# A routed-expert kernel on one core: gathers released by transposes, and a small write on GpSimd between gathers

## The chip, the cores and the metric

One core of one Trainium2 chip. The time is that of one execution on the device, in microseconds (us). Engines are called TensorE (PE, with its weight loads PEld), VectorE (DVE), ScalarE (ACT), GpSimd (POOL) and SyncE (SP).

## What is computed

The input is x of 4 x 512 tokens of 256 numbers. It is normalised row by row, and three things are added up:

```python
x = x + attn(xn, W_q, W_kv, W_o) + ffn(xn, shared experts, routed experts, router)
# attn: q and kv by head (16 of 16 numbers), Fourier transform, each divided by its norm,
#   kv summed over time (cumsum), product, inverse transform, times W_o
# ffn: 2 shared experts on every token, and 32 routed experts of 256 -> 176 -> 256,
#   of which each token takes its top 6, weighted by renormalised softmax probabilities
```

## The kernel before

The program has a start, a loop over blocks (written out, not a hardware loop) and a tail.

The start (to about 72 us) loads x and weights, computes the router, and sorts the 12288 pairs of token and expert into 127 blocks (NBLK) of 128 rows that each belong to one expert. `token_of` holds the token of each row of each block; `row_of` holds, for every token, the six rows of `y_dram` in which its experts' results will lie. The normalised tokens are written to `xs_dram`, each as fp16 high and low parts with its 32 gates.

In the loop each block passes these stations, in this order:

- GpSimd issues a gather (L449), an indirect DMA of 128 rows from `xs_dram` into one of XRING = 13 buffers `xg`. Some of these lie in tile XR and some in TR.
- TensorE transposes the block (L1020, semaphore `s_T`), VectorE copies it to SBUF (L807, `s_X`).
- TensorE does the first layer (L1044, 12 matmuls), ScalarE bias and ReLU (L570), VectorE the fp16 high and low parts (L812, L816).
- TensorE does the second layer (L1061, 6 matmuls), ScalarE scales the rows by their gates (L580, semaphore `s_Y`), and SyncE stores 128 KB to `y_dram` (L404).

TensorE's order is written out by `pipeline`: in step n it does the second layer of block n - 3, the first layer of block n and the transposes of block n + 3. ScalarE does the rows of block n - 3 and the ReLU of block n. All engines run through their own lists and meet at semaphores only.

GpSimd may issue the gather of block `blk` once its buffer is free, that is once `s_Y` says that block blk - 13 has passed L580. For the first 13 blocks, whose buffers are free from the start, a wait on `s_X` with AHEAD = 3 keeps gathers 4 to 12 from being issued at once.

In the tail GpSimd issues 96 gathers (L460): for each of 16 token tiles six gathers of 128 rows of 256 fp32 numbers from `y_dram`. There are four sets of six buffers, so the gathers of tile t wait (`s_sum`) until VectorE has added the rows of tile t - 4. Meanwhile the attention and the shared experts are computed, batch by batch (four batches): TensorE does `spectra` (L1089), `shared_units` (L1103), `norms` (L1115, semaphore `s_nm`), `spread` (L1124, `s_ex`) and `second_layers` (L1143, `s_o`); ScalarE does L603, L605, the square root L610, L618, L630 and others; VectorE runs the additions of gathered rows (L899) and of the rest (L902) with the steps of the attention of the next batch (L835 to L878) between them.

Of the kernel before, what the change touches and what calls it, by code (L numbers as in the profile page):

```python
# [25 lines left out]
F32, F16, I32, U16, U8 = mybir.dt.float32, mybir.dt.float16, mybir.dt.int32, mybir.dt.uint16, mybir.dt.uint8  # L26

P = 128
# [15 lines left out]
TOPK = 6  # L44
# [32 lines left out]
def build(nc, a, out):  # L77
# [6 lines left out]
    with ctx:  # L84
        def sb(name, shape, dt):
            return ctx.enter_context(nc.sbuf_tensor(name, shape, dt))

        def sem(name):
            return ctx.enter_context(nc.semaphore(name))
# [111 lines left out]
        std, rstd, rstd1, t16a, t16b = (sb(n, [P, NT], F32) for n in ("std", "rstd", "rstd1", "t16a", "t16b"))  # L201
        rwc = sb("rwc", [P, KD, E], F32)
        warm = sb("warm", [P, 1], F32)
        gates = sb("gates", [P, NT, E], F32)
        m8 = sb("m8", [P, NT, 8], F32)
        cnt, nblk, cum, first = (sb(n, [P, E], F32) for n in ("cnt", "nblk", "cum", "first"))
# [46 lines left out]
        s_lists = sem("s_lists")  # L253
        s_bias = sem("s_bias")
        s_hold = sem("s_hold")

        s_g = [sem(f"s_g{r}") for r in range(XRING)]


        s_T, s_X, s_H, s_R, s_C, s_S, s_L, s_Y = (sem("s_" + n) for n in "TXHRCSLY")  # L260
# [13 lines left out]
        s_o = sem("s_o")  # L274
        s_out = sem("s_out")

        AHEAD = 3
        PIECES = NT // 2
        PIECE_AT = [56 + 7 * n for n in range(PIECES)]
        XT_AT = [6 + 8 * g for g in range(B)]  # L280
# [16 lines left out]
        def rows_added(b, tt):  # L297

            return added(b - (tt < LATE), "rows", (tt - LATE) % TB, TOPK - 1)
# [17 lines left out]
        def high_done(step):  # L317

            return 4 * min(step + 1, POOL_STEPS) + 2 * max(0, step + 1 - POOL_STEPS)

        def stored(r):

            return 16 * len(range(r, NBLK, RING))
# [14 lines left out]
        def split(step):  # L338

            raw = [raw_first(step), raw_second(step)]  # L340
            if step == NW - 1:
                return [(raw[0], cut(W1, step * G1, G1 // 2, F16), cut(W1, step * G1 + G1 // 2, G1 // 2, F16)),
                        (raw[1], w2sh, w2sl)]
            both = [cut(W1, step * G1, G1, F16).rearrange("p (e s n) -> p e s n", e=GS, s=2),
                    cut(W2, step * G2, G2, F16, rows=HC).rearrange("p (e s n) -> p e s n", e=GS, s=2)]
            return [(r.rearrange("p (e n) -> p e n", e=GS), w[:, :, 0, :], w[:, :, 1, :]) for r, w in zip(raw, both)]
# [25 lines left out]
        with nc.Block() as block:  # L372
# [43 lines left out]
            @block.gpsimd  # L416
            def _(eng):

                eng.wait_ge(s_log, 1)
                eng.memset(again, 1.0).then_inc(s_again, 1)  # L420
                eng.wait_ge(s_again, 1)
                eng.memset(again.rearrange("p (e t) -> p e t", e=E)[:, :, 0], 0.0).then_inc(s_again, 1)

                for g in range(B):
                    t = slice(g * TB, (g + 1) * TB)
                    eng.wait_ge(s_xh, g + 1)
                    eng.tensor_tensor(xs[:, t, 1, :], xn[:, t, :], xs[:, t, 0, :], ALU.subtract).then_inc(s_xs, TB)
                def low(step):
                    eng.wait_ge(s_wh, high_done(step))
                    for raw, w_hi, w_lo in split(step):  # L430
                        eng.tensor_tensor(w_lo, raw, w_hi, ALU.subtract).then_inc(s_wp, 1)

                eng.wait_ge(s_exp, 2)
                eng.tensor_tensor(gates[:, :, :], prb[:, :, :], mask, ALU.mult).then_inc(s_prod, 1)
                for step in range(POOL_STEPS):
                    low(step)
                eng.wait_ge(s_rcp, 1)
                eng.tensor_tensor(gates[:, :, :], gates[:, :, :], t16b[:, :].unsqueeze(2).to_broadcast([P, NT, E]),
                                  ALU.mult).then_inc(s_gates, 1)

                eng.wait_ge(s_lists, 2)
                eng.wait_ge(s_xsd, 16)
                eng.wait_ge(s_gd, 16)
                for blk in range(NBLK):
                    if blk >= XRING:
                        eng.wait_ge(s_Y, blk - XRING + 1)
                    elif blk > AHEAD:
                        eng.wait_ge(s_X, blk - AHEAD)
                    eng.indirect_dma_start(  # L449
                        out=xg[blk % XRING].bitcast(U16), out_offset=None, in_=xs_dram,  # L450
                        in_offset=bass.IndirectOffsetOnAxis(ap=token_of[:, blk:blk + 1], axis=0)).then_inc(s_g[blk % XRING], 16)

                for r in range(RING):
                    eng.wait_ge(s_yd[r], stored(r))
                eng.wait_ge(s_L, NBLK)
                for t in range(NT):
                    r = t % ROWS
                    eng.wait_ge(s_sum, rows_added(t // ROWS - 1, r))
                    for k in range(TOPK):
                        eng.indirect_dma_start(  # L460
                            out=rows[r][k], out_offset=None, in_=y_dram,
                            in_offset=bass.IndirectOffsetOnAxis(ap=row_of[:, t, k:k + 1], axis=0)).then_inc(s_r[r], 16)

            @block.scalar
            def _(eng):
# [778 lines left out]
```

## Time and profile before

| what | value |
|---|---|
| median of 3 runs | 531.06 us |
| lowest and highest | 526.02 and 537.28 us |
| the profiled execution | 530.64 us |
| its span, first to last instruction | 528.8 us |
| mean granted TensorE clock, share of full | 0.839 |
| loop, first to last gather of tokens | 72.4 to 310.3 us |
| tail, first gather of results to the end | 328.7 to 528.8 us |

The profiled execution is a run of its own. Its span leaves out 1.8 us that its time has, and its time is 0.4 us under the median. In rows of a timeline the number in brackets is how long the engine sat idle before the instruction, and what ended that; "issue" means that the profile shows nothing it waited for, and "remote" that it shows a semaphore but no instruction that just set it.

### The profile page before, as it was taken

The numbers are of one execution on the slowest core, as the hardware profiler recorded it, in microseconds if no ns is written. First come the engines' busy times: TensorE is split into PE (matmuls) and PEld (weight loads), VectorE is DVE, ScalarE is ACT, GpSimd is POOL, SyncE is SP. The second block draws the span as 40 slices with busy tenths as digits, with TensorE's granted clock in tenths as the row PEclk, the third lists the DMA queues.
The fourth block names the chain that finished last, engine by engine and source line by source line (L and its number), as shares of the span: only waits on it lengthen the run. The fifth ranks groups of instructions, "written<-read, shape, count | busy, mean of one in ns | idle before, by whom it ended". The sixth has DMA issues, their size and how long they took to land.

```text
span 528.8 us, 11012 instructions
## 1 busy us (share of the span) xinstructions
PE 379.8 (72%) x3670; PEld 294.3 (56%) x3670; DVE 318.0 (60%) x811; ACT 233.2 (44%) x552; POOL 251.4 (48%) x239
## 2 busy tenths in 40 slices
PE   5832847697989988899998899500793976991247
PEld 4421526496888777888787786300472453570124
DVE  3899987598956466566555573100873742970393
ACT  3673765478746555445444566101441402520110
POOL 0274044665555455555455421775464473687300
PEclk9956557889999999999999999755687765987579
DMA  8999823476775455555454444632122131323201
GB/s 244 287 245 315 279 81 83 136 179 178 191 184 169 135 162 148 161 159 148 142 163 143 143 136 144 205 105 84 31 81 79 50 113 51 96 80 101 78 21 40
DMA packets 53737, 73.63 MB, mean 139 GB/s; under 512 B 17461, under 2 KB 42071, under 8 KB 53687
## 3 DMA queue, kind: packets, MB, share of 16 engines
q1 hardware_dynamic: 37984, 38.78, 24.4%
q0 software_dynamic: 10704, 31.32, 21.2%
q10 hardware_dynamic: 4999, 2.88, 1.9%
q8 instruction: 30, 0.49, 0.4%
q14 instruction: 20, 0.16, 0.1%
HBM read 49.75 MB, written 21.10 MB: 134 GB/s over the span
## 4 chain that ended last, share of the span: by engine, by line
PE 50%; issue 18%; DVE 17%; another core or an unknown queue 7%; ACT 4%; DMA 1%; DVEq 1%; ACTq 0%
PE ps L1044 15%; PE ps L1061 14%; PE ps L1143 5%; PE ps L1020 4%; PE ps L1089 3%; DVE W L899 3%; DVE W L788 2%; PE ps L1008 2%; DVE XR L693 2%; PE ps L1103 2%; PE ps L1115 2%; ACT TR L570 2%; DVE TR L816 1%; PE ps L940 1%
## 5 line engine op out<-in xcount | busy, mean ns | idle before, releaser
L449 POOL DMA_INDIRECT XR<-xs_dram,token_of x100 | 101.9, 1019 | 107.5 <-ACT XR L580 63.6
L1061 PE MATMUL ps<-W,TR 88*128 x762 | 109.0, 274 | 15.7 <-issue 9.9
L1044 PE MATMUL ps<-TR,W 128*88 128x128 f16 x1524 | 109.7, 222 | 6.0 <-issue 3.7
L570 ACT ACTIVATE TR<-ps,b1s 88x128 f32<-88x128 f32 x254 | 78.8, 365 | 79.6 <-PE ps L1044 73.8
L1044 PEld LDWEIGHTS ps<-TR,W 128*88 x1524 | 101.6, 122 | 11.8 <-issue 5.3
L460 POOL DMA_INDIRECT W<-y_dram,row_of x56 | 63.9, 1141 | 60.7 <-DVE W L899 26.8
L807 DVE COPY TR<-ps 128x512 f16<-128x512 f16 x127 | 52.8, 416 | 62.1 <-PE ps L1020 46.4
L1061 PEld LDWEIGHTS ps<-W,TR 88*128 88x128 f16 x762 | 68.2, 98 | 32.3 <-issue 20.9
L816 DVE TENSOR_TENSOR TR<-TR 88x256 f16<-88x256 f32 x127 | 53.8, 424 | 4.4
L580 ACT ACTIVATE XR<-ps,XR 128x256 f32<-128x256 f32 x100 | 47.3, 473 | 19.7 <-PE ps L1061 15.3
L1143 PE MATMUL ps<-bwh,W 128*128 128x256 f16 x96 | 24.7, 334 | 38.3 <-DVE W L902 29.8
L1020 PE MATMUL ps<-ch,XR 128*128 128x128 f16 x400 | 40.5, 223 | 13.0 <-DVE TR L807 5.7
L812 DVE CAST TR<-TR 88x256 f16<-88x256 f32 x127 | 36.5, 287 | 12.7 <-ACT TR L570 12.6
L449 POOL DMA_INDIRECT TR<-xs_dram,token_of x27 | 27.1, 1004 | 21.1 <-ACT XR L580 13.8
L1143 PEld LDWEIGHTS ps<-bwh,W 128*128 (+1 forms) x96 | 11.6, 121 | 44.0 <-issue 32.1
L1020 PEld LDWEIGHTS ps<-ch,XR 128*128 128x128 f16 x400 | 27.1, 100 | 15.3 <-issue 13.9
L899 DVE TENSOR_TENSOR W<-W 128x256 f32<-128x256 f32 (+1 forms) x56 | 23.0, 410 | 18.6 <-DMA W<-y_dram,row_of 17.6
L1124 PE MATMUL ps<-cf,W 128*128 128x128 f32 x32 | 5.3, 317 | 35.9 <-ACT W L630 35.9
L1143 PE MATMUL ps<-W 128*128 128x256 f16 (+1 forms) x144 | 24.1, 317 | 7.0 <-issue 7.0
L849 DVE TENSOR_TENSOR TR<-W,ps 128x1024 f32<-128x1024 f32 x4 | 4.9, 1221 | 38.9 <-remote 34.9
L477 ACT ACTIVATE W<-W 128x704 f16<-128x704 f32 (+1 forms) x30 | 26.2, 917 | 4.6 <-DVE W L788 4.5
L460 POOL DMA_INDIRECT GR<-y_dram,row_of x24 | 23.9, 994 | 8.9 <-issue 7.0
(152 smaller groups left out, 575.8 us busy)
## 6 DMA issues: line engine op xcount, KB each, us to landing
y_dram<-XR SPq DMA_DIRECT2D x127, 128.0 KB
W<-in_w SPq DMA_DIRECT2D x30, 352.0 KB
XR<-in_x SPq DMA_DIRECT2D x4, 512.0 KB, 7.7
xs_dram<-SR ACTq DMA_DIRECT2D x1, 2048.0 KB, 29.6
W<-in_x SPq DMA_DIRECT2D x1, 2048.0 KB
out<-W SPq DMA_DIRECT2D x16, 128.0 KB
XR<-xs_dram,token_of POOLq DMA_INDIRECT x100
GR<-in_w SPq DMA_DIRECT2D x3, 352.0 KB, 17.4
```

The source lines that it names most:

```text
L449: eng.indirect_dma_start(out=xg[blk % XRING].bitcast(U16), out_offset=None, in_=xs_dram, in_offset=bass.IndirectOffsetOnAxis(ap=token_of[: ...
L460: eng.indirect_dma_start(out=rows[r][k], out_offset=None, in_=y_dram, in_offset=bass.IndirectOffsetOnAxis(ap=row_of[:, t, k:k + 1], axis=0 ...
L570: eng.activation(h32[:, r, m, :], ps_h[blk % 3][:, m * P:(m + 1) * P], ACT.Relu, bias=bias[m], scale=1.0 / SC).then_inc(s_R, 1)
L580: eng.activation(yb[:, slot, :], ps_y[blk % 3], ACT.Copy, scale=share).then_inc(s_Y, 1)
L807: eng.tensor_copy(xgT[:, blk % RING, :, :].rearrange("p c s -> p (c s)"), ps_x[blk % 2]).then_inc(s_X, 1)
L812: eng.tensor_copy(h_hi[:, blk % RING, :, :], h32[:, blk % RING, :, :]).then_inc(s_C, 1)
L816: eng.tensor_tensor(h_lo[:, blk % RING, :, :], h32[:, blk % RING, :, :], h_hi[:, blk % RING, :, :], ALU.subtract).then_inc(s_S, 1)
L899: ins = eng.tensor_tensor(tile, rows[slot][k[0]], tile, ALU.add)
L1020: ins = eng.transpose(ps_x[blk % 2][:, c * P:(c + 1) * P], xg[r][:, c * P:(c + 1) * P], ident16)
L1044: ins = eng.matmul(ps_h[blk % 3][:, m * P:(m + 1) * P], w1[m, k, part], xgT[:, r, x_part, :], start=(j == 0), stop=(j == 3 * KD - 1))
L1061: ins = eng.matmul(ps_y[blk % 3], h[:, r, m, :], w2[m, part], start=(j == 0), stop=(j == 5))
L1143: ins = eng.matmul(ps[4 + tt % 2][:, 0:D], lhs, rhs, start=(j == 0), stop=(j == len(parts) - 1))
```

## The change

Two things are changed.

In the loop the gather of block `blk`, for every block from 5 on, waits on `s_T` until the transposes of block blk - 5 are done. The wait on `s_Y` for the buffer stays for blocks from 13 on. The first five gathers are free, where before it was four. The wait on `s_X` is gone.

In the tail GpSimd writes zeros to a new tile `pause` of 128 x 32 fp32 following every second gather (k = 1, 3, 5 of each token tile), 48 times in all. Nothing reads the tile. Each write but the first is preceded by a wait until the one before it has finished.

```diff
+        pause = sb("pause", [P, 32], F32)
...
+        s_pause = sem("s_pause")
...
-        AHEAD = 3
+        AHEAD = 4
...
                 for blk in range(NBLK):
                     if blk >= XRING:
                         eng.wait_ge(s_Y, blk - XRING + 1)
-                    elif blk > AHEAD:
-                        eng.wait_ge(s_X, blk - AHEAD)
+                    if blk > AHEAD:
+                        eng.wait_ge(s_T, blk - AHEAD)
                     eng.indirect_dma_start(
...
                         eng.indirect_dma_start(
                             out=rows[r][k], out_offset=None, in_=y_dram,
                             in_offset=bass.IndirectOffsetOnAxis(ap=row_of[:, t, k:k + 1], axis=0)).then_inc(s_r[r], 16)
+                        if k % 2 == 1:
+                            if t or k > 1:
+                                eng.wait_ge(s_pause, TOPK // 2 * t + k // 2)
+                            eng.memset(pause[:, :], 0.0).then_inc(s_pause, 1)
```

## Rows read from the trace of the kernel before

**Rows 1.** The page, the chain that ended last: its shares by engine.
```profile
PE 50%; issue 18%; DVE 17%; another core or an unknown queue 7%; ACT 4%; DMA 1%; DVEq 1%; ACTq 0%
```

**Rows 2.** Busy time by stretch: PE, PEld, DVE, ACT, POOL, clock, DMA share, GB/s.
```profile
150.00:310.00 160.00, 144.74 (x1906) 128.44 (x1907) 94.15 (x276) 84.17 (x263) 83.10 (x86) 1.00 0.53 154
325.00:529.00 204.00, 117.34 (x669) 73.31 (x666) 94.19 (x188) 46.42 (x82) 102.92 (x96) 0.73 0.28 85
```

**Rows 3.** Timeline of TensorE behind the last token gather: start, length, group.
```profile
313.40 0.84 PE L1044 MATMUL ps<-TR,W 128*88 128x128 f16 x12
...
314.95 0.84 PE L1044 MATMUL ps<-TR,W 128*88 128x128 f16 x12
```

**Rows 4.** Timeline of all engines in the loop, one stop.
```profile
251.44 0.95 POOL L449 DMA_INDIRECT XR<-xs_dram,token_of  x1 [0.31 <-issue]
...
253.19 0.61 PE L1061 MATMUL ps<-W,TR 88*128 x4 [0.44 <-issue]
253.24 0.62 ACT L570 ACTIVATE TR<-ps,b1s 88x128 f32<-88x128 f32 x2 [2.70 <-PE ps L1044]
...
254.49 0.97 POOL L449 DMA_INDIRECT XR<-xs_dram,token_of  x1 [2.10 <-ACT XR L580]
```

**Rows 5.** Timeline of GpSimd, then of TensorE, from 94 to 106 us.
```profile
94.71 1.08 POOL L449 DMA_INDIRECT TR<-xs_dram,token_of  x1 [0.30 <-issue]
...
102.95 0.94 POOL L449 DMA_INDIRECT XR<-xs_dram,token_of  x1 [0.30 <-issue]
...
100.07 0.33 PE L1044 MATMUL ps<-TR,W 128*88 128x128 f16 x3 [0.41 <-issue]
```

**Rows 6.** Timeline in the tail: four places at which several engines stop.
```profile
333.92 3.64 PE L1115 MATMUL ps<-cf,TR 128*128 128x16 f32 x32
...
365.03 0.95 POOL L460 DMA_INDIRECT W<-y_dram,row_of  x1 [0.30 <-issue]
367.69 1.28 ACT L610 ACT_TABLE_LOAD   x1 [34.47 <-issue]
...
396.69 1.10 PE L1124 MATMUL ps<-cf,W 128*128 128x128 f32 x8
...
405.87 1.22 DVE L849 TENSOR_TENSOR TR<-W,ps 128x1024 f32<-128x1024 f32 x1 [11.58 <-remote]
...
424.99 5.05 PE L1115 MATMUL ps<-cf,TR 128*128 128x16 f32 x32
...
443.54 0.28 ACT L610 ACTIVATE sv<-ps 128x128 f32<-128x128 f32 x1 [20.52 <-remote]
...
474.89 1.09 PE L1124 MATMUL ps<-cf,W 128*128 128x128 f32 x8
...
493.69 0.95 POOL L460 DMA_INDIRECT W<-y_dram,row_of  x1 [0.30 <-issue]
497.11 1.22 DVE L849 TENSOR_TENSOR TR<-W,ps 128x1024 f32<-128x1024 f32 x1 [23.28 <-remote]
```

**Rows 7.** Groups by line, GpSimd: busy us, mean ns, idle time before.
```profile
L460 POOL DMA_INDIRECT W<-y_dram,row_of x56 | 63.9, 1141 | 60.7 <-DVE W L899 26.8 <-DMA y_dram<-XR 18.3 <-issue 15.5
...
L422 POOL MEMSET TR<- 128x32 f16 x1 | 0.4, 407 | 0.1
...
L1237 POOL MEMSET const-float32-0.0<- 128x1 f32 x1 | 0.1, 99 | 0.3 <-issue 0.3
```

**Rows 8.** Timeline of the first token gather and the first transposes.
```profile
72.44 1.12 POOL L449 DMA_INDIRECT XR<-xs_dram,token_of  x1 [19.71 <-DVE token_of L782]
...
75.55 0.58 PE L1020 MATMUL ps<-ch,XR 128*128 128x128 f16 x4 [4.11 <-DMA XR<-xs_dram,token_of]
```

**Rows 9.** The chain that ended last, in order of time, its end.
```profile
518.49 0.43 DVE W L899
519.06 0.43 DVE W L899
...
520.44 5.29 PE ps L1143 x42
```

## The prediction, made before the changed kernel was run

> **What bounds the kernel now.** I read the chain that ended last first. Half of it is TensorE, and a quarter is "issue" or an unknown queue, so time in which no work of an engine is named [rows 1]. The busy time by stretch says where that lies: from 150 to 310 us TensorE is busy nearly all the time at full clock, from 325 us to the end it is busy 117 of 204 us at a mean clock of 0.73, and no other engine is above 103 [rows 2]. So the loop is bound by TensorE, and the tail by waits. The next view is the timeline, once for each.
>
> In the loop a block costs TensorE 1.555 us when nothing disturbs it: the first layers of two blocks start at 313.40 and 314.95, behind the last token gather [rows 3]. Between 150 and 310 us there are 86 gathers, so 86 blocks in 160 us, which is 1.86 us a block [rows 2]. The missing 0.305 us x 86 = 26 us is not spread evenly. It comes in stops. In the one shown, GpSimd issues its third gather in a row with 0.3 us between them; TensorE halts inside the second layer with nothing that it waits for, ScalarE and VectorE have waited 2.7 and 2.3 us for it, and all go on together at 253.2 us, 0.8 us after GpSimd ended its run at 252.39 [rows 4]. Then three blocks' worth of `s_Y` comes in quick succession, releases three gathers back to back, and the next stop follows. From 94.7 to 103.9 us GpSimd issues eight in a row, because from block 13 on the wait is on buffers that were free long ago. TensorE then crawls, three matmuls for each gather [rows 5].
>
> The tail shows the same at a larger size. Four times TensorE has ended the group that others wait for, and they start only after GpSimd's run of gathers is over: the norms end at 337.56 and ScalarE goes on at 367.69, 1.7 us after the last gather of that run; `spread` ends at 397.79 and VectorE goes on at 405.87; norms 430.04 and 443.54; `spread` 475.98 and 497.11, again 2.5 us after a last gather [rows 6]. That is 30.1 + 8.1 + 13.5 + 21.1 = 72.8 us. I read these as one mechanism: while GpSimd issues gathers back to back, TensorE's signals, and at last its instructions, are held up, until GpSimd is still for about a microsecond. The profile does not name it; it only shows the order of events each time.
>
> **The Trainium skill speaks against this reading.** "SBUF — State Buffer", section "Who interferes with whom", says that TensorE and ScalarE never wait for another engine's ports and that only VectorE and GpSimd share a pair. Rows 6 show TensorE's followers held for 73 us beside GpSimd's runs, so at most the cause is not a port of SBUF. By that rule alone both parts would be mere delays of GpSimd; this is the slower rival below.
>
> **The change part by part.**
>
> *The loop's release.* Nothing is added but a wait on another semaphore. In TensorE's order the transposes of block n - 5 are in step n - 8 and the second layer of block n - 13, from which `s_Y` comes, in step n - 10. So the new wait is the later one by two steps, and the gather comes once per 1.555 us, when TensorE has got so far. A gather takes 0.95 us and 0.3 us to the next [rows 4], so there is 0.6 us between two instead of 0.3 us, and no run forms unless a stop has made one. TensorE, the engine that is held, now paces the engine that holds it. What this is worth: between nothing and all of the 26 us in 150 to 310 us. I take half, 13 us, because no row shows a steady pace of 1.555 us, and 0.6 us is less than the 0.8 us after which the engines went on. The run of eight cannot happen any more. Around it (97 to 106 us) the blocks took about 6 us more than at 1.555 us each, and I take 5 us. Together 18 us, with ends 0 and 36.
>
> What stands behind the new wait on GpSimd's queue is only the next gathers. TensorE waits for them: a gather is released five steps, 5 x 1.555 = 7.8 us, ahead of its transposes. From the start of the first gather to the first transposes are 3.1 us, with the issue in it [rows 8]. 4.7 us are left, so I cost the shorter lead at nothing; beyond 7.8 us each microsecond of landing would be one on TensorE. At the start gathers 4 to 6 are released earlier than before, up to seven in a row. TensorE there waits for VectorE's weight splits, which hides a stop, and by the burst of eight it would cost up to 5 us otherwise.
>
> *The writes in the tail.* They add 48 instructions to GpSimd. The own wait is on a write two gathers back and so is met. The nearest rows of a write are 0.10 us for one element a partition and 0.41 us for 32 of 2 bytes [rows 7]. With the gap to the next instruction I bound the cost by 0.1 and 0.7 us and take 0.35, near the second row without its stride. 48 x 0.35 = 17 us on GpSimd. What they may give: after each pair of gathers GpSimd's gap is not 0.3 but some 0.65 us, and no run is longer than two. Runs of two in the loop were not followed by a stop, runs of three nearly always.
>
> If the four holds end, the tail would be 72.8 us shorter by TensorE's and VectorE's chain. But then GpSimd is late next. It is busy 102.9 us with 96 gathers [rows 2], and with 96 x 0.30 us between them [rows 6] and the 17 us of writes this is 149 us. From 328.7 us that ends at 477 us, where now the last gather ends at 494.6. Behind it come the landing, 2.0 us from the end of the issue [rows 8], six additions at 0.57 us and the last second layers with the store, 8.4 us from 520.44 to 528.8 [rows 9]: 14 us, against 34 us now, since the attention of the last batch has then been done. The end is 491 us, and the gain 38 us. Its ends are a loss of 10 us (the writes lengthen the holds: 72.8 / 1.25 = 58 gathers lie in them, so 29 writes x 0.35) and a gain of 55 us (writes of 0.1 us and fewer gathers that VectorE delays).
>
> **The sum.** 528.8 us of span - 18 - 38 = 472.8 us, and 1.8 us around the span: 475 us. The profiled execution is 0.4 us under the median of 531.06, so nothing is to be added for that.
>
> **The rivals.**
>
> *The writes are too short to end the holds, the loop gains.* For: 0.65 us is below the 0.8 us of rows 4 and far below the 1.7 and 2.5 us of rows 6. Against: the hold sets in only after several gathers, so something fills up, and a somewhat slower pace may keep it from filling. 530.6 - 18 + 10 = 523 us.
>
> *The tail gains, the loop doesn't*, because one gather every 1.555 us holds TensorE as much as three in 3.7 us and a pause: 530.6 - 38 = 493 us. Halves of both would give some 505 us.
>
> *Slower.* The holds have another cause and GpSimd's runs only accompany them, or the gaps must be longer than either part makes them. Then the writes lengthen GpSimd's runs by 0.35 us a pair and the engines wait for their ends: +10 us, up to +17 us if GpSimd's last gather decides throughout, and the earlier gathers at the start cost up to 5 us. 530.6 + 13 = 544 us. It decides if the gap that ends a hold is longer than 0.3 us plus the write. For it: 58 gaps of 0.3 us ended none of the four holds. By the skill's rule above, the time would be this one too.
>
> *The change doesn't do what it says* only if the `s_T` wait were met already when `s_Y` comes, which the order of steps excludes while TensorE isn't ahead of ScalarE by more than two blocks; it would be the case of 493 us.
>
> **How the numbers follow.** Both parts work: 0.50, at 475 us, its own range 455 to 495. Writes too short: 0.15, at 523. Tail only: 0.10, at 493. Halves: 0.08, at 505. Slower: 0.17, at 544. The range from 455 to 530 leaves out the slower case and a little below. A change of 2% is 10.6 us, about what a measurement here can tell from none, as three runs spread over 11 us. Under 520.4 us fall the first, third and fourth case and a small part of the second: 0.70. Within 2%: the rest of the second and the mildest of the slower: 0.15. Above 541.7 us: 0.15.
>
> **What the changed profile would show.** Token gathers no longer in threes at 1.25 us but one in some 1.6 us, with their idle time ended by L1020; no run of eight at 94 us; blocks in 150 to 310 us under 1.75 us each; the loop's last gather before 295 us. In the tail no wait of ScalarE or VectorE on TensorE over 5 us while L1115 and L1124 have long ended, GpSimd at a pace of about 2.85 us a pair, and the end 10 to 15 us behind the last gather. The prediction is wrong if the holds stand in the tail (the writes are too short), if L1020 waits for gathers (the lead is), or if the write takes over 0.7 us.

## The result and the profile after

The changed kernel takes 521.07 us (median of ten runs), the kernel before 531.23 us beside it: a ratio of 0.980 with a 95% interval of 0.976 to 0.985. Medians are of all runs; ratios leave out runs over 1.5% above the fastest of their kernel (one at 899 us here), a table below says "no ratio" where too few others were left, and the profiles of "start only" and of "224 after each, loop and tail" are of such slower runs. 475 us was predicted. The profiled execution took 522.17 us, with a span of 520.4 us and a mean clock of 0.823.

Where the 8.4 us of span went: the first gather of the tail comes at 315.04 us instead of 328.7 us, 13.7 us earlier, and from there to the end it takes 205.3 us instead of 200.1 us, 5.2 us more. So the loop gained and the tail did not.

*The loop.* First the timeline of GpSimd alone, from 96 us, where eight gathers in a row were issued before [rows 5]; then TensorE in the same place; then one stop at 154 us, of several engines.

```profile
96.13 1.03 POOL L451 DMA_INDIRECT XR<-xs_dram,token_of  x1 [1.22 <-PE ps L1026]
97.47 0.95 POOL L451 DMA_INDIRECT XR<-xs_dram,token_of  x1 [0.30 <-issue]
99.01 0.95 POOL L451 DMA_INDIRECT XR<-xs_dram,token_of  x1 [0.59 <-issue]
101.45 0.96 POOL L451 DMA_INDIRECT XR<-xs_dram,token_of  x1 [1.49 <-PE ps L1026]
...
100.59 0.84 PE L1050 MATMUL ps<-TR,W 128*88 128x128 f16 x12
...
102.14 0.84 PE L1050 MATMUL ps<-TR,W 128*88 128x128 f16 x12
...
154.22 1.16 POOL L451 DMA_INDIRECT XR<-xs_dram,token_of  x1 [0.43 <-issue]
...
155.70 0.22 PE L1050 MATMUL ps<-TR,W 128*88 128x128 f16 x1 [0.34 <-issue]
...
155.82 0.62 ACT L576 ACTIVATE TR<-ps,b1s 88x128 f32<-88x128 f32 x2 [0.34 <-remote]
155.88 0.42 DVE L813 COPY TR<-ps 128x512 f16<-128x512 f16 x1 [1.33 <-remote]
```

Of the waits that end before a token gather 29 are now ended by the transposes (L1026), as the change says; 20 are still ended by ScalarE's rows (L586, the buffer), where before 46 were. The run of eight is gone, and two first layers there stand 1.55 us apart, where TensorE crawled before. But pairs and triples at 0.3 us still form, and the stop at 154 us is of the old kind: the twelfth matmul of a first layer comes 0.34 us late, just after the gather ended at 155.38, and ScalarE and VectorE go on with it. By counts over the whole loop: runs of three or more gathers (starts less than 1.35 us apart) fell from 19 to 4, and the pace from gather 30 to gather 126 went from 1.869 to 1.784 us a block. One profile's pace scatters: the ten kernels below whose loop is the same as here have 1.765 to 1.826 us, and the one whose loop is that of before has 1.895.

*The tail.* Busy time by stretch (PE, PEld, DVE, ACT, POOL, clock, DMA share, GB/s), beside [rows 2], and GpSimd's groups by line, beside [rows 7].

```profile
325.00:521.00 196.00, 115.24 (x596) 70.50 (x596) 94.34 (x188) 41.44 (x73) 101.02 (x132) 0.67 0.24 71
```

```profile
L462 POOL DMA_INDIRECT W<-y_dram,row_of x56 | 63.0, 1125 | 55.9 <-DVE W L905 28.4 <-DMA y_dram<-XR 15.2 <-issue 12.3
...
L468 POOL MEMSET pause<- 128x32 f32 x48 | 6.8, 142 | 0.0
```

48 writes, 0.142 us each, and no idle time before them. How they sit between the gathers shows in the timeline of GpSimd from the first gather of the tail:

```profile
315.04 0.95 POOL L462 DMA_INDIRECT W<-y_dram,row_of  x1 [15.15 <-DMA y_dram<-XR]
316.29 0.95 POOL L462 DMA_INDIRECT W<-y_dram,row_of  x1 [0.31 <-issue]
317.24 0.14 POOL L468 MEMSET pause<- 128x32 f32 x1
317.54 0.95 POOL L462 DMA_INDIRECT W<-y_dram,row_of  x1 [0.17 <-issue]
318.80 0.95 POOL L462 DMA_INDIRECT W<-y_dram,row_of  x1 [0.30 <-issue]
```

The write starts the moment the gather ends, and the next gather starts 0.17 us behind the write. From 317.24 to 317.54 are 0.30 us, just what lies between two gathers without a write (317.54 to 318.80 is 0.95 + 0.31). The write fills the gap that was there anyway and adds nothing to it. And so the four holds of [rows 6] (a hold is the time by which a group's follower starts late although TensorE has ended the group) stand nearly as they were:

```profile
320.29 3.64 PE L1121 MATMUL ps<-cf,TR 128*128 128x16 f32 x32
...
352.38 0.14 POOL L468 MEMSET pause<- 128x32 f32 x1
353.98 1.28 ACT L616 ACT_TABLE_LOAD   x1 [34.38 <-remote]
...
385.73 1.09 PE L1130 MATMUL ps<-cf,W 128*128 128x128 f32 x8
...
392.24 1.22 DVE L855 TENSOR_TENSOR TR<-W,ps 128x1024 f32<-128x1024 f32 x1 [11.71 <-remote]
...
410.96 5.43 PE L1121 MATMUL ps<-cf,TR 128*128 128x16 f32 x32
...
430.01 0.28 ACT L616 ACTIVATE sv<-ps 128x128 f32<-128x128 f32 x1 [21.03 <-remote]
...
466.60 0.54 PE L1130 MATMUL ps<-cf,W 128*128 128x128 f32 x3 [0.45 <-issue]
...
482.86 0.15 POOL L468 MEMSET pause<- 128x32 f32 x1
486.58 1.22 DVE L855 TENSOR_TENSOR TR<-W,ps 128x1024 f32<-128x1024 f32 x1 [24.61 <-remote]
```

The first hold is 353.98 - 323.93 = 30.0 us (30.1 before), the others 5.4, 13.6 and 19.5 us, 68.5 us in all against 72.8 us. Each ends 1.6 to 3.7 us after the end of the last issue of a run. The trace's record of semaphore updates says on which side the delay lies: the updates that the four followers wait for stand 29.9, 5.3, 13.5 and 19.3 us behind the end of TensorE's last matmul, and each follower starts 0.1 us after its update; for the groups that nothing held the update comes 0.01 to 0.02 us after the end. So TensorE's signal is late, and not ScalarE or VectorE (the ends of matmuls are modelled in the profile). By the record of DMA packets the four updates come 0.0, 0.5, 1.5 and 2.1 us after the last packet of the run's last gather, so the holds last until the transfers are over too. The loading of instructions doesn't end them: no packet of the instruction queues starts in the 8 us before any of the four ends. TensorE's own matmuls crawl in such a stretch, one in 1.4 to 2.1 us beside one gather in 1.26 us:

```profile
420.51 0.37 PE L1149 MATMUL ps<-bwh,W 128*128 128x256 f16 x1 [1.76 <-issue]
420.95 0.95 POOL L462 DMA_INDIRECT GR<-y_dram,row_of  x1 [0.30 <-issue]
...
422.65 0.37 PE L1149 MATMUL ps<-W 128*128 128x256 f16 x1 [1.77 <-issue]
...
424.09 0.37 PE L1149 MATMUL ps<-W 128*128 128x256 f16 x1 [1.07 <-issue]
```

The chain that ended last, in order of time, has in it the first hold, up to the late update at 353.87, and a stretch of 24.5 us up to the end of the last hold, both with no engine's work in them and no releaser that the profile can name (the chain of before has 23.15 us at the latter place):

```profile
319.60 34.27 another core or an unknown queue
359.74 1.97 PE ps L1130 x8
...
461.98 24.53 another core or an unknown queue x2
502.53 14.77 PE ps L1149 x84
```

### The profile page after: what moved, and what is told of

Read it like the earlier page. It is cut to its first block, busy times and chain, and to the rows that moved or that the text cites. A ratio compares the mean times of both kernels' runs of the same rounds, so it can differ in the third digit from the quotient of the medians.

```text
span 520.4 us, 11174 instructions
## 1 busy us (share of the span) xinstructions
PE 383.8 (74%) x3670; PEld 298.2 (57%) x3670; DVE 317.7 (61%) x811; ACT 233.8 (45%) x552; POOL 262.7 (50%) x287
## 4 chain that ended last, share of the span: by engine, by line
PE 51%; DVE 14%; another core or an unknown queue 14%; issue 10%; ACT 5%; DMA 5%; POOL 1%; DVEq 1%; ACTq 0%; POOLq 0%
PE ps L1050 15%; PE ps L1067 13%; PE ps L1149 7%; PE ps L1026 5%; PE ps L1095 3%; DMA xs_dram<-XR 3%; PE ps L1109 2%; DVE XR L699 2%; PE ps L1121 2%; ACT TR L576 2%; DVE W L905 1%; DVE W L794 1%; ACT W L483 1%; PE ps L946 1%
## 5 line engine op out<-in xcount | busy, mean ns | idle before, releaser
L451 POOL DMA_INDIRECT XR<-xs_dram,token_of x100 | 106.6, 1066 | 94.9 <-PE ps L1026 30.3
L1067 PE MATMUL ps<-W,TR 88*128 x762 | 104.2, 272 | 7.3 <-DVE TR L822 4.7
L586 ACT ACTIVATE XR<-ps,XR 128x256 f32<-128x256 f32 x100 | 47.3, 473 | 39.8 <-PE ps L1067 36.8
L822 DVE TENSOR_TENSOR TR<-TR 88x256 f16<-88x256 f32 x127 | 53.5, 422 | 4.4
L1149 PE MATMUL ps<-bwh,W 128*128 128x256 f16 x96 | 26.7, 351 | 32.2 <-DVE W L908 22.9
L1026 PE MATMUL ps<-ch,XR 128*128 128x128 f16 x400 | 40.0, 222 | 12.5 <-DMA XR<-xs_dram,token_of 9.0
L1026 PEld LDWEIGHTS ps<-ch,XR 128*128 128x128 f16 x400 | 26.6, 99 | 16.2 <-issue 12.9
L1130 PE MATMUL ps<-cf,W 128*128 128x128 f32 x32 | 6.7, 355 | 37.5 <-ACT W L636 35.8
L1149 PE MATMUL ps<-W 128*128 128x256 f16 (+1 forms) x144 | 27.4, 349 | 7.0 <-issue 7.0
## 6 DMA issues: line engine op xcount, KB each, us to landing
xs_dram<-SR ACTq DMA_DIRECT2D x1, 2048.0 KB, 30.1
```

The source lines that it names most:

```text
L451: eng.indirect_dma_start(out=xg[blk % XRING].bitcast(U16), out_offset=None, in_=xs_dram, in_offset=bass.IndirectOffsetOnAxis(ap=token_of[: ...
L586: eng.activation(yb[:, slot, :], ps_y[blk % 3], ACT.Copy, scale=share).then_inc(s_Y, 1)
L822: eng.tensor_tensor(h_lo[:, blk % RING, :, :], h32[:, blk % RING, :, :], h_hi[:, blk % RING, :, :], ALU.subtract).then_inc(s_S, 1)
L1026: ins = eng.transpose(ps_x[blk % 2][:, c * P:(c + 1) * P], xg[r][:, c * P:(c + 1) * P], ident16)
L1067: ins = eng.matmul(ps_y[blk % 3], h[:, r, m, :], w2[m, part], start=(j == 0), stop=(j == 5))
L1149: ins = eng.matmul(ps[4 + tt % 2][:, 0:D], lhs, rhs, start=(j == 0), stop=(j == len(parts) - 1))
```

## The experiments

The theory after the result: T1, GpSimd's gathers issued at 0.3 us gaps hold TensorE's signals, and the write failed only because it hid in the gap; a longer one works. Rivals: T2, the holds have another cause (transfers, landings, VectorE) and no pause of GpSimd ends them; T3, in the loop the same. In the tables "holds" is the sum of the holds over all eight groups (norms and `spread` of four batches, as which of them are held differs between profiles), "tail" the time from the first gather of results to the end, both of the one profiled execution; the kernel before has 72.8 us of holds. The ratio is against the kernel before on the same chip beside it, with its 95% interval.

**The two parts apart.**

```diff
 # loop only: without the tile, its semaphore and
-                            eng.memset(pause[:, :], 0.0).then_inc(s_pause, 1)
 # writes only: the loop of before, with its AHEAD = 3
-                    if blk > AHEAD:
-                        eng.wait_ge(s_T, blk - AHEAD)
+                    elif blk > AHEAD:
+                        eng.wait_ge(s_X, blk - AHEAD)
```

> The changed kernel without the 48 writes: only the loop's release is changed. Theory A (the writes do nothing, because a write of 0.14 us falls into the 0.3 us that GpSimd leaves between two gathers anyway: a pair of gathers takes 2.51 us with it and 2.50 without): the time is that of the changed kernel within 0.5%, 518 to 522 us, the tail's holds stay near 69 us and the tail near 205 us. Rival B (the writes end part of the holds, or lengthen them): the time moves by 3 us or more, to 515 or 525 us.

> The kernel before with only the 48 writes added in the tail. Theory A: 531 us as before within 0.5%; the whole gain of the change comes from the loop. Rival B (the writes carry part of the gain of 10 us): 526 us or less.

| | us | ratio | holds | tail |
|---|---|---|---|---|
| loop only | 520.35 | 0.984 (0.974 to 0.994) | 50.0 | 196.1 |
| writes only | 533.88 | 1.007 (1.001 to 1.013) | 61.8 | 199.0 |

The loop's release carries the whole gain of the change within the intervals, 8.7 us of 529.08 by the medians. The writes alone are at best worth nothing, although the holds come out smaller in both profiles than in the changed kernel's. The sums differ by 3 to 23 us between profiles whose tails have the same code (72.8 and 50.0 without writes, 68.5, 61.8 and 71.3 with them), and the profile of "loop only" is its fastest run, 514.87 us; a difference of that size in one profile shows no effect of an edit.

**A longer write, and a wait in its place.**

```diff
-        pause = sb("pause", [P, 32], F32)
+        pause = sb("pause", [P, 768], F32)
 # the other kernel: no writes; ahead of each token tile's six gathers
+                    if t:
+                        eng.wait_ge(s_r[(t - 1) % ROWS], 16 * TOPK * ((t - 1) // ROWS + 1))
```

> The changed kernel with a tile of 768 instead of 32 numbers a partition, so each write lasts some 0.8 to 0.9 us and GpSimd stands about 1.1 us between two pairs of gathers. Theory H (runs of gathers at 0.3 us distance hold TensorE's signals, and a stillness of about 1 us ends a hold): the holds behind norms and spread fall from 69 us to under 15 us; GpSimd becomes the bound, 132 + 48 x 0.8 = 170 us for its gathers, the last ends at 485 us, the time is 495 to 505 us. Rival C (the holds have another cause, the runs only accompany them): the holds stay and grow by the slower pace, 535 to 550 us.

> The changed kernel without writes; instead GpSimd waits before each token tile's six gathers until the six of the tile before have landed, so it stands about 2 us after every six gathers and has nothing in flight then. Theory H: no hold outlasts a run of six, 7.5 us; the holds fall from 69 to under 25 us, and GpSimd needs 16 x 9.7 = 155 us for its gathers, so the time is 485 to 500 us. Rival C: the holds stay tied to something else and the tail gets longer by up to 15 x 2 = 30 us, 530 to 550 us.

| | us | ratio | holds | tail |
|---|---|---|---|---|
| write of 768 | 491.86 | 0.932 (0.922 to 0.941) | about 0 | 173.8 |
| wait for the landing | 501.06 | 0.947 (0.937 to 0.957) | about 1 | 185.1 |

GpSimd in the tail with the write of 768, then ScalarE's square root and VectorE's first step behind `spread`:

```profile
316.16 0.95 POOL L462 DMA_INDIRECT W<-y_dram,row_of  x1 [0.30 <-issue]
...
317.11 0.75 POOL L468 MEMSET pause<- 128x768 f32 x1
...
318.03 0.95 POOL L462 DMA_INDIRECT W<-y_dram,row_of  x1 [0.17 <-issue]
...
323.94 1.28 ACT L616 ACT_TABLE_LOAD   x1 [4.46 <-issue]
...
340.36 1.22 DVE L855 TENSOR_TENSOR TR<-W,ps 128x1024 f32<-128x1024 f32 x1 [1.80 <-PE ps L1130]
```

One number changed, the width of a tile that nobody reads. The write still starts at once behind the gather, but it is longer than the gap: 0.92 us between two gathers instead of 0.30. ScalarE goes on 0.1 us after the norms, not 30 us after. All four holds are gone, and by the ratios 26 us with them (0.980 - 0.932, of 531). T2 falls, as a pause of GpSimd does end the holds. The second kernel has no write at all; it stops GpSimd after each six gathers in another way, and its holds go too. So it is the pause and not the write that works. Both kernels also space out the transfers of the gathers, and the second lets them all land, so neither says whether the issues or the transfers hold TensorE's signals. 495 to 505 us were expected of the first and 485 to 500 us of the second; the holds did what was expected, the times lie just outside. The second is 9 us slower than the kernel with the writes, with a tail 11 us longer.

The busy time from 315 to 480 us, first of the changed kernel, then of the one with the write of 768:

```profile
315.00:480.00 165.00, 102.73 (x528) 62.76 (x525) 71.26 (x141) 41.40 (x74) 106.64 (x140) 0.68 0.31 92
```

```profile
315.00:480.00 165.00, 103.78 (x617) 68.13 (x616) 93.85 (x186) 45.55 (x80) 136.70 (x144) 0.78 0.33 98
```

In the same 165 us VectorE gets through 186 operations instead of 141, and TensorE through 617 matmuls instead of 528 in about the same busy time: its mean granted clock is 0.78 there instead of 0.68, where in the changed kernel the engine had stood idle or crawled for up to 36 us at a time.

**How long must the gap be?** After every second gather, sizes between; then the same after every gather, and 768 after every third.

```diff
+        pause = sb("pause", [P, 224], F32)        # another: [P, 448]
 # after every gather, [P, 224]; others: [P, 32], [P, 320]
-                        if k % 2 == 1:
-                            if t or k > 1:
-                                eng.wait_ge(s_pause, TOPK // 2 * t + k // 2)
+                        if t or k:
+                            eng.wait_ge(s_pause, TOPK * t + k)
 # after every third, [P, 768]
+                        if k % 3 == 2:
```

> The changed kernel with writes of 224 numbers a partition in the tail. From the writes measured, 0.14 us for 32 and 0.75 us for 768, it lasts 0.30 us, and GpSimd is without a gather for 0.47 us between two pairs, against 0.31 us in the changed kernel and 0.92 us with 768. If the holds end gradually with the share of time that GpSimd is still: holds near 35 us, 500 to 510 us. If a threshold near the 0.8 us seen in the loop decides: holds near 60 us as in the changed kernel, 518 to 526 us. If any stillness above 0.31 us suffices: holds under 10 us and, as GpSimd is faster than with 768, 480 to 488 us.

> The same with 448 numbers: the write lasts 0.49 us, GpSimd is without a gather for 0.65 us between two pairs, the very gap that the prediction took for the 32 numbers. If that gap is enough, the prediction failed only in the size of the gap: holds under 10 us, 480 to 490 us. If it isn't (threshold at 0.8 us), the mechanism of the tail was over-rated as well: holds over 40 us, 510 us or more.

> The changed kernel with a write of 224 numbers (0.30 us) following every gather of the tail: GpSimd is without a gather for 0.47 us behind each one, 1.42 us from gather to gather. The share of time without a gather is 0.33, as with 448 numbers following every second (493 us), the longest gap is 0.47 us, as with 224 following every second (510 us). If the share decides: 488 to 497 us. If the longest gap decides: 505 to 515 us.

> The changed kernel with writes of 768 numbers (0.75 us) following every third gather of the tail instead of every second: runs of three, GpSimd's 16 fewer writes end its last gather 10 us earlier. If runs of three are still short enough: holds under 15 us, 482 to 489 us. If not: holds of 20 us or more and 492 to 500 us.

> The changed kernel with its write of 32 numbers (0.14 us) following every gather of the tail instead of every second. If stillness of GpSimd is what counts, nothing changes, since such a write falls into the 0.31 us between two gathers: 518 to 522 us, holds of 50 us or more. If an instruction other than a gather is what ends a hold: under 500 us as with the writes of 224 following each gather.

> The kernel with writes of 224 following every gather of the tail once more, beside the next one. The tail of the last experiment was the same, instruction by instruction, and took 188 us instead of 166. If 0.47 us behind each gather is simply near the point at which holds set in, this one lies anywhere between 480 and 500 us; if it is well above it, 479 to 485 us again.

> The same with 320 numbers: the write lasts 0.38 us, 0.55 us without a gather behind each one, 1.50 us from gather to gather, so GpSimd's 96 gathers take 8 us more than with 224. If 0.47 us was near the edge: holds under 3 us in every run, 486 to 492 us with little scatter. If it was not: 8 us slower than the repeated 224 throughout.

| numbers a partition, after | write | gap behind it | us | ratio | holds | tail |
|---|---|---|---|---|---|---|
| 32, every gather | 0.14 | 0.31 | 525.92 | 0.997 (0.989 to 1.005) | 73.7 | 208.4 |
| 32, every second (the change) | 0.14 | 0.30 | 521.07 | 0.980 (0.976 to 0.985) | 68.5 | 205.3 |
| 224, every second | 0.30 | 0.47 | 509.83 | no ratio | 22 | 188.8 |
| 448, every second | 0.49 | 0.65 | 493.13 | 0.925 (0.917 to 0.933) | 27 | 171.9 |
| 768, every second | 0.75 | 0.92 | 491.86 | 0.932 (0.922 to 0.941) | 0 | 173.8 |
| 768, every third | 0.75 | 0.92 | 483.53 | 0.920 (0.912 to 0.928) | 1 | 170.2 |
| 224, every gather | 0.30 | 0.47 | 481.08 | 0.919 (0.911 to 0.928) | 8 | 165.5 |
| the same again | 0.30 | 0.47 | 484.92 | 0.918 (0.912 to 0.924) | 10 | 168.2 |
| 320, every gather | 0.38 | 0.55 | 485.60 | 0.921 (0.915 to 0.927) | 0 | 167.0 |

GpSimd with 224 after every gather, and ScalarE there; then the same with 32:

```profile
315.29 0.30 POOL L467 MEMSET pause<- 128x224 f32 x1
315.75 0.95 POOL L462 DMA_INDIRECT W<-y_dram,row_of  x1 [0.17 <-issue]
...
323.77 1.28 ACT L615 ACT_TABLE_LOAD   x1 [4.88 <-PE ps L1120]
```

```profile
319.17 0.14 POOL L467 MEMSET pause<- 128x32 f32 x1
319.48 0.95 POOL L462 DMA_INDIRECT W<-y_dram,row_of  x1 [0.17 <-issue]
...
360.74 1.28 ACT L615 ACT_TABLE_LOAD   x1 [37.95 <-remote]
```

Twice as many writes of the original size do nothing: the gap stays 0.31 us, the first hold is even longer. The same number of writes that stretch the gap by 0.16 us take nearly all the holds away. The edge for gaps at every gather lies between 0.31 and 0.47 us, as far as these profiles go. For 32 after every gather 518 to 522 us were expected, a little too low. For 224 after every gather the record has 488 to 497 or 505 to 515 us, by which of two rules decides, the share of time without a gather or the longest gap; 481.08 us is under both, so neither rule holds.

For gaps at every second gather it is not sharp: with 224 and 448 the holds sum to 22 and 27 us, and yet the tails are 17 and 33 us shorter than the changed kernel's (the runs with 224 lie between 504 and 516 us, and the profile is of the fastest). The holds are thus not all that is lost; TensorE's crawl between them goes as well, and the sum of the holds in one profile is a rough measure. What is best is no longer the longest pause: with few holds GpSimd is the bound. With 448 or 768 after every second, 768 after every third and 224 or 320 after each it never waits between its first and last gather of the tail, where it waited 37 us in the changed kernel. 224 after each gather (96 x 0.17 = 16 us of added gaps) and 768 after every third (32 x 0.62 = 20 us) come out 1% under 768 after every second (48 x 0.62 = 30 us), with intervals that overlap. 320 after each adds 8 us of gaps to 224 and was expected to take 8 us more; it took 0.7 us more, and its gathers were shorter, 1.04 us on average against 1.10 us. The three fastest versions can't be told apart by their intervals.

**The loop.** The release for the start only, then writes in the loop as well, then a loop with no gathers beyond the first thirteen.

```diff
 # the start only
-                    if blk > AHEAD:
+                    if AHEAD < blk < 26:
 # tail of 768, loop: 384 after every second gather (the tail's waits on s_pause count these too)
+                    if blk % 2 == 1:
+                        if blk > 1:
+                            eng.wait_ge(s_pause, blk // 2)
+                        eng.memset(pause[:, 0:384], 0.0).then_inc(s_pause, 1)
 # tail of 768, loop: 224 after each (another: 224 after each in the tail too)
+                    if blk:
+                        eng.wait_ge(s_pause, blk)
+                    eng.memset(pause[:, 0:224], 0.0).then_inc(s_pause, 1)
 # tail of 768, loop without gathers
-                for blk in range(NBLK):
+                for blk in range(XRING):
...
-                    eng.wait_ge(s_g[r], 16 * (blk // XRING + 1))
+                    eng.wait_ge(s_g[r], 16)
```

> The changed kernel with the wait on the transposes for blocks 5 to 25 alone; from block 26 on the gathers are released by the buffers (ScalarE's rows), as before. If the loop's gain is the run of eight gathers at block 13 alone: 520 us as the changed kernel, the last token gather 298 to 302 us. If the steady pace carries two thirds of it (1.87 us a block before, 1.78 to 1.81 after, over 96 blocks): 526 to 529 us, the last token gather at 305 to 308 us and again some 15 runs of three.

> The kernel with writes of 768 in the tail, and in the loop a write of 384 numbers (0.43 us) following every second token gather, so a pair takes 2.8 us, less than the 3.11 us of two undisturbed blocks. If stillness of GpSimd is what TensorE lacks in the loop as in the tail: the pace falls from 1.80 to under 1.68 us a block and the time from 492 to 475 to 482 us. If the stops in the loop have another cause (or GpSimd becomes the bound after each one): 490 to 495 us and a pace of 1.80.

> Tail with writes of 768 as the best so far; in the loop a write of 224 numbers (0.30 us) following every token gather, so two gathers are at least 1.42 us apart. If what is left of the loop's stops (1.78 us a block against 1.555) comes from gathers at 1.25 us distance, the pace falls under 1.70 and the time to 480 to 485 us; if not, 490 to 494 us.

> Tail with writes of 768; in the loop only the first 13 token gathers are issued, and all later blocks compute on what these left in the buffers, so the results are of other tokens. It leaves out 114 gathers of 147 KB. If gathers are the cause of all stops in the loop: 1.56 to 1.60 us a block, and 492 less 20 to 25 us is 467 to 472 us. If a part of the stops is of another origin (stores, loading of instructions): above 1.65 us a block and 475 us or more.

> A write of 224 numbers (0.30 us) following every gather, in the loop and in the tail: the two best parts together. If they add up (tail 481 us with it, loop 4 us less than with the plain release): 475 to 479 us. If the loop's writes give nothing beside the faster tail: 480 to 483 us.

| | us | ratio | pace, us a block | runs of 3 or more |
|---|---|---|---|---|
| before | | | 1.869 | 19 |
| the change | 521.07 | 0.980 (0.976 to 0.985) | 1.784 | 4 |
| start only | 532.96 | 1.002 (0.997 to 1.006) | 1.903 | 21 |
| tail of 768 alone | 491.86 | 0.932 (0.922 to 0.941) | 1.810 | 2 |
| and 384 after every second | 490.71 | 0.925 (0.918 to 0.932) | 1.779 | 0 |
| and 224 after each | 487.59 | 0.930 (0.922 to 0.937) | 1.750 | 0 |
| no gathers | 469.38 | 0.895 (0.888 to 0.901) | 1.58 (first layers) | |
| 224 after each, loop and tail | 503.62 | no ratio | 1.796 | 0 |

The release for the start alone gives nothing in the time, where 526 to 529 us were expected. At block 26, where the wait changes back to the buffers, and those have been free for long, six gathers stand in a row, the one at 120.33 us and five behind it, in place of the eight:

```profile
122.10 0.95 POOL L451 DMA_INDIRECT XR<-xs_dram,token_of  x1 [0.30 <-issue]
123.35 1.23 POOL L451 DMA_INDIRECT XR<-xs_dram,token_of  x1 [0.30 <-issue]
...
127.37 0.94 POOL L451 DMA_INDIRECT XR<-xs_dram,token_of  x1 [0.30 <-issue]
```

It doesn't take back all that was saved: from the first token gather to gather 40 this profile has 71.4 us, the kernel before 74.9 us and the changed one 72.0 us. Of the 3.6 us ahead of the kernel before 2.5 us are left at gather 126, and behind the loop the scatter between profiles is larger than that.

Then what the loop would be worth in full. The kernel without gathers computes blocks 13 and on from rows that earlier blocks left in the buffers, so its output is wrong; it serves for its time alone. TensorE in its loop:

```profile
200.79 0.83 PE L1048 MATMUL ps<-TR,W 128*88 128x128 f16 x12
...
202.34 0.84 PE L1048 MATMUL ps<-TR,W 128*88 128x128 f16 x12
...
203.89 0.84 PE L1048 MATMUL ps<-TR,W 128*88 128x128 f16 x12
```

1.55 us a block, the price of [rows 3]; over 150 to 280 us it is 1.58 us on average, counted by first layers, with TensorE busy 129.5 of 130 us. So nearly all stops are due to the gathers, be it to their issue or to their transfers, which this run takes away together. But spacing them out recovers nothing that shows. With 384 after every second gather there are no runs of three at all, and the pace is still 1.779 us, within the 1.765 to 1.826 us of the kernels with the plain release; the ratios agree (0.925 against 0.932, with intervals that overlap), and the 475 to 482 us or the pace under 1.68 us that spacing should have given are missed. One place of that kernel, where two gathers are enough:

```profile
199.25 0.95 POOL L451 DMA_INDIRECT XR<-xs_dram,token_of  x1 [0.16 <-issue]
...
199.39 0.86 PE L1053 MATMUL ps<-TR,W 128*88 128x128 f16 x12
...
200.51 0.95 POOL L451 DMA_INDIRECT XR<-xs_dram,token_of  x1 [0.30 <-issue]
...
201.40 0.62 ACT L579 ACTIVATE TR<-ps,b1s 88x128 f32<-88x128 f32 x2 [1.41 <-PE ps L1053]
```

The first layer ends at 200.25 us, ScalarE, which waits for it alone, starts at 201.40, when the second gather is all but issued. With 224 after each gather, no two starts closer than 1.35 us, the pace is 1.750 us in one kernel and 1.796 us in the other with this loop, so still some 0.2 us a block over the free loop, and 487.59 us lies between the two times expected. So in the loop gathers cost something even when none follows another closely. Going from 19 runs of three to 4 was worth some 0.08 us a block; whether going from 4 to none is worth anything is not shown.

The last kernel of the table is a miss: writes of 224 after each gather in both places should have given 475 to 483 us and gave 503.62 us; its fastest run, 493.77 us, misses as well. Its first hold is gone as in the tail-only version, but later ones stand, 27 us in all (one profile, of a run of 504.93 us). The code of its tail is that of the 481 us version. Why the holds come back in it isn't settled. The gap of 0.47 us may be next to the edge, where small differences in when the runs begin decide; that is argued, not shown, and the repeat of the tail-only version, expected anywhere between 480 and 500 us if it were so, stayed at 483 to 486 us.

## Why the prediction was wrong, point by point

**What bounds the kernel** was read rightly. The holds depend on how densely GpSimd's gathers follow each other: the same 96 gathers with other gaps have holds of 73 us or of none. That the issues do it and not the transfers, which are spaced with them, is not shown. The Trainium skill's rule that TensorE and ScalarE wait on nobody ("SBUF — State Buffer", "Who interferes with whom") gives no account of this: ScalarE stood 30 us behind a finished group, and stood 0.1 us once the gap was 0.92 us. That rule is about SBUF's ports, and no run here shows which resource is held instead.

**The failed step** is "after each pair of gathers GpSimd's gap is not 0.3 but some 0.65 us". It was worked out as the old gap plus a write of 0.35 us. Two things were wrong. The write took 0.14 us, within the bounds given (0.1 to 0.7) but far below the value taken; and, what decides, the two do not add. The 0.30 us between two gathers is mostly time in which a following write can run: write + 0.17 us takes its place, so all up to 0.13 us is free and has no effect. The tail's term was -38 us. Measured in the profile it was +5 us, and the writes alone moved the kernel by a ratio of 1.007. The gap that the prediction assumed exists in the kernel with 448 numbers: 0.65 us exactly, and it takes 493.13 us, some 29 us under the change by the ratios (0.980 - 0.925 of 531). So a gap of that size would have paid three quarters of the term; the edit as written does not reach it. Even there the holds don't all end, as the term had assumed: 27 us of them stand in that profile, and the end lies 25 us behind the last gather, not 14. The premise that runs of two aren't followed by a stop fails as well, in the loop too: with pairs only the pace was 1.779 us.

**The rest of the tail's sum** holds where the gaps are really longer. Predicted for a GpSimd that is late next: 148 us from the first gather to the last one's end, and 14 us behind it. With 224 after each gather, whose added 96 x 0.17 = 16 us are nearly the 17 us of the sum: 314.3 to 464.2 us is 150 us, and 15.7 us behind it.

**The loop's term** was 18 us. Up to the tail's first gather 13.7 us came of it, by the ratio of the loop alone 8.5 us with an interval of 3 to 14 us. In its pieces: the run of eight was costed at 5 us, and the first thirty gathers take 4.0 us less (57.5 to 53.5 us); the steady part at "half, 13 us", which is 0.15 us a block, and it is 0.085 us x 96 = 8.1 us (4 to 10 us with the paces of the other kernels with this loop). Then 3.2 us less from the last token gather to the tail, which had no term, and 1.7 us lost by a later start. The line "under 1.75 us each" is missed with 1.784, and the last token gather comes at 298.9 us, not before 295. That the new wait is always the later one is wrong too: 20 times it was still the buffer that released a gather. Half was too much because it took the stops to be a matter of runs only; spaced gathers cost too. The shorter lead cost nothing in the steady loop, as said: between 150 and 300 us no transposes wait for a landing, before or after. All waits of transposes for a landing lie at the loop's start, in the first 87 us of the execution: 5.1 us in the kernel before, 9.0 us in the changed one, and 4.7 us in the profile of the loop alone.

**The rivals.** "The writes are too short to end the holds, the loop gains", 523 us at 0.15, is what happened, 2 us from the median, though the pause was not only too short but no longer than the gap of before. Its sum comes so near by luck: it takes 18 us for the loop, which gave 8.5 us by its ratio, and charges 10 us in the tail for writes that took no time of GpSimd. "Slower" is excluded in its first reason, another cause: longer gaps end the holds. Its second, that the gaps must be longer than either part makes them, is what held, but without the 10 us that it charged, as the writes lengthened no run. "Tail only" is wrong in both halves. The time lies in the range only because the rival at 523 us was taken into it; that is luck of the width and bears out nothing of the 475 us. What should have been seen before: the trace of before has no write behind a gather, so the gap behind one was unknown at both ends. Zero, with the write hidden in the gap, belonged among its bounds, and from it follows that the change's effect in the tail is nothing, at a chance well over 0.15.

**Still open:** by what GpSimd's issue holds TensorE's signals; where between 0.31 and 0.47 us the edge lies, and why the version with 224 in both places has holds again; why spaced gathers in the loop cost 0.2 us a block; in both places, how much is the issue and how much the transfer, for which a run with the same issues and smaller transfers is missing; whether small writes cost something (1.007 against 1 with 48 of them and the loop of before, 0.997 with 96 and the new loop against 0.984 without) or nothing (0.980 with 48 and the new loop).

## What to carry to other kernels

An instruction put in to make a pause must be longer than the gap it is put into: look in the trace at what the gap becomes, not at how long the instruction is, and if no row shows the pair side by side, "it hides and does nothing" is a case with a price. Where engines stand still with their inputs finished while GpSimd issues indirect DMAs back to back, space the issues (here 0.47 to 0.55 us after each; 8% of the kernel with the loop's release, some 6% by themselves), but no more than is needed, since the issuer is next on the path. And let a throttle hold for the whole loop: taken off in the middle it let the queue catch up in one burst of six here, and no gain was left in the time.

## What the runs showed of the hardware

- GpSimd issues an indirect DMA of 128 rows in 0.95 us, back to back one every 1.25 us. A write of zeros to n fp32 numbers a partition behind it starts at once and takes 0.14 us for 32, 0.30 for 224, 0.38 for 320, 0.49 for 448 and 0.75 us for 768 (0.83 ns a number); the next issue follows 0.17 us behind it.
- With 0.3 us between issues TensorE's followers in the tail were held up to 30 us (33 us in two other profiles), with 0.55 us at every gather not at all. TensorE's semaphore update was late by that time (353.87 us, for a last matmul that ended at 323.93 us), and the follower started 0.1 us behind it.
- From 315 to 480 us TensorE's mean granted clock was 0.68 in the changed kernel, with holds, and 0.78 with writes of 768, without: there it did 617 matmuls in 103.8 us of busy time, against 528 in 102.7 us.
